# Sub layer of the one-expert blocks: 512 tokens moving past stationary weights

### What is the reference?

```python
x = x + lora(x, A[lang], B[lang]) + emb[lang][:, None, :]
# hidden 1024, common and expert low-rank parts, relu between
x = x + ffn(x, wi, wo, common, experts[expert])
# the sub layer: W is [8, 256, 256], bias [8, 256]
x = x + einsum('bnh,boh->bno', x, W[expert]) + bias[expert][:, None, :]
# the profile layer
z = relu(einsum('bsh,bhk->bsk', x, down_w[profile]) + down_b[profile])
y = x + einsum('bsk,bkh->bsh', z, up_w[profile]) + up_b[profile]
x = x + layernorm(y) * ln_g[profile] + ln_b[profile]
```

### What does the change do?

In the nine one-expert blocks (`pure`) the block's sub table, high and low part, is copied by DMA into `sub_w` while the block before it is worked on. TensorE holds 128x128 pieces of it and moves all 512 tokens past them, for both output halves. The stationary data of the copied high and low tokens (`x2p`) is not made; the block's high and low parts stand in `x1p`. ScalarE evicts the result with a bias column, once in full and once as the high part for the down layer; VectorE makes the low part. Transposes make token rows only for the residual that the profile layer adds. The bias columns are made once, in the front, by four small matmuls. Some tables share memory, and the steps up to 9 are written out in place of the first two turns of the loop. The other seven blocks keep the old form.

```diff
+            def load_sub(blk):
+                if not pure(blk):
+                    return
+                e = expert_ids(mybir.EngineType.SP, blk * BR, 1)[0]
+                if first_block(blk):
+                    wait_chunk(sp, SUB_CHUNKS[-1])
+                    sp.wait_ge(factor_split, 4)
+                else:
+                    sp.wait_ge(x3_psum, 2 * blk)
+                for part in range(2):
+                    w = f32(w_sub[:, part, :]).rearrange("p (k e o) -> p k e o", k=KD, e=EXPERTS)
+                    sp.dma_start(f32(sub_w[:, part, :]).rearrange("p (k o) -> p k o", k=KD),
+                                 w[:, :, bass.ds(e, 1), :].rearrange("p k a o -> p k (a o)")).then_inc(sub_landed, 16)
...
+            def sub_columns():
+                for k in range(KD):
+                    last = nc.tensor.matmul(count_bank[:, k * PURE:(k + 1) * PURE], sub_rows[:, k * P:(k + 1) * P], hot_b[:, :],
+                                            start=True, stop=True)
+                last.then_inc(sub_psum, 1)
...
+            def x3_pure(blk, par):
+                pe.wait_ge(sub_landed, 32 * (blk + 1))
+                for o in range(KD):
+                    for k in range(KD):
+                        if o == 0:
+                            pe.wait_ge(x2_lo, 2 * blk + k + 1)
+                        last = mm3(pure_x3_bank[o][:, :],
+                                   lambda part: sub_w[:, part, k * D + o * P:k * D + (o + 1) * P],
+                                   lambda part: x1p[:, par, part, k, :], k == 0, k == KD - 1)
+                    last.then_inc(x3_psum, 1)
+
+            def rows_pure(blk, half, par):
+                pe.wait_ge(x3_cols, 2 * blk + 2)
+                for t in range(PAIRS):
+                    at = (half * PAIRS + t) * P
+                    for k in range(KD):
+                        last = nc.tensor.transpose(pure_rows_bank[half][:, t * D + k * P:t * D + (k + 1) * P],
+                                                   x1[:, par, k, at:at + P], ident[:, :])
+                last.then_inc(x3t_psum, 1)
...
-                    x3_of(blk_t, 0, experts_of(blk_t, 0))
+                    if not pure(blk_t):
+                        x3_of(blk_t, 0, experts_of(blk_t, 0))
                 outputs(n, par, 1)
+                if tail and pure(blk_t):
+                    x3_pure(blk_t, 1 - par)
                 hidden(n, par, 3)
                 if tail:
                     pe.wait_ge(y_rows, 2 * blk_t)
-                    x3t(blk_t, 0)
+                    if pure(blk_t):
+                        rows_pure(blk_t, 0, 1 - par)
+                    else:
+                        x3t(blk_t, 0)
                 outputs(n, par, 2)
                 if tail:
                     ps = z_of(blk_t, 0)
                 hidden(n, par, 4)
...
                 if tail:
                     pe.wait_ge(zt_biased, 2 * blk_t + 1)
-                    x3_of(blk_t, 1, es)
+                    if pure(blk_t):
+                        rows_pure(blk_t, 1, 1 - par)
+                    else:
+                        x3_of(blk_t, 1, es)
                     y_of(blk_t, 0, ps)
                 hidden(n, par, 5)
                 outputs(n, par, 4)
                 if tail:
                     pe.wait_ge(y_rows, 2 * blk_t + 1)
-                    x3t(blk_t, 1)
+                    if pure(blk_t):
+                        pe.wait_ge(x3_rows, 2 * blk_t + 2)
+                    else:
+                        x3t(blk_t, 1)
...
+            def x2_pure(blk, par):
+                for k in range(KD):
+                    act.wait_ge(x2_full, 2 * blk + k + 1)
+                    copy(x1p[:, par, 0, k, :], x1[:, par, k, :]).then_inc(x2_hi, 1)
+
+            def x3_pure(blk, par):
+
+                if first_block(blk):
+                    act.wait_ge(sub_cols_made, 1)
+                for o in range(KD):
+                    act.wait_ge(x3_psum, 2 * blk + o + 1)
+                    bias = sub_cols[:, o, blk:blk + 1]
+                    nc.scalar.activation(x1[:, par, o, :], pure_x3_bank[o][:, :], ACT.Identity, bias=bias).then_inc(x3_cols, 1)
+                    if o == 0:
+                        act.wait_ge(z_psum, 2 * blk)
+                    nc.scalar.activation(by_half[:, :, o, :, 0, :],
+                                         pure_x3_bank[o][:, :].rearrange("p (h r c) -> p h r c", h=2, c=SEQ),
+                                         ACT.Identity, bias=bias).then_inc(x3t_hi, 1)
+
+            def rows_pure(blk, half):
+                if not first_block(blk):
+                    act.wait_ge(out_rows, 2 * blk - 1 + half)
+                act.wait_ge(x3t_psum, 2 * blk + half + 1)
+                copy(x3[:, half, :], pure_rows_bank[half][:, :]).then_inc(x3_rows, 1)
...
+            def x2lo_pure(blk, par):
+                for k in range(KD):
+                    dve.wait_ge(x2_hi, 2 * blk + k + 1)
+                    V.tensor_tensor(x1p[:, par, 1, k, :], x1[:, par, k, :], f32(x1p[:, par, 0, k, :]),
+                                    ALU.subtract).then_inc(x2_lo, 1)
+
+            def x3lo_pure(blk, par):
+                for k in range(KD):
+                    dve.wait_ge(x3_cols, 2 * blk + k + 1)
+                    dve.wait_ge(x3t_hi, 2 * blk + k + 1)
+                    V.tensor_tensor(by_half[:, :, k, :, 1, :], x1[:, par, k, :].rearrange("p (h r c) -> p h r c", h=2, c=SEQ),
+                                    f32(by_half[:, :, k, :, 0, :]), ALU.subtract).then_inc(x3t_lo, 1)
```

More of the change, by code:

```diff
@@ L103, in build @@
         id_col = sb("id_col", [P, 4])
-        seq = sb("seq", [P, P])
-        ones = sb("ones", [P, P])
         hot_e = sb("hot_e", [P, EXPERTS])
@@ L120, in build @@
         found = sb("found", [P, 5, EXPERTS])
-        listed = sb("listed", [P, 4 * FIRST])
         hots = sb("hots", [EXPERTS, 2, FIRST])
-        emb = sb("emb", [LANGS, D])
         affine = sb("affine", [P, 3])
@@ L127, in build @@
         mask = sb("mask", [P, 2, ROWS])
-        down_bias = sb("down_bias", [PROFILES, BOTTLE])
         row_cols = sb("row_cols", [P, KD + 1, ROWS])
@@ L142, in build @@
         hp = sb("hp", [P, 2, 2, BT], F32R)
-        x2p = sb("x2p", [P, KD * PAIRS * 4 * SEQ], F32R)
+        parts = sb("parts", [P, 2, KD * HR * 2 * SEQ], F32R)
+        x2p = parts[:, 0, :]
         x3lo = sb("x3lo", [P, PAIRS * D])
-        x3p = sb("x3p", [P, KD, HR, 2, SEQ], F32R)
+        hot_b = sb("hot_b", [EXPERTS, PURE])
+        sub_cols = sb("sub_cols", [P, KD, PURE])
         zpad = sb("zpad", [P, 2, HR * P], F32R)
@@ L149, in build @@
         sub_bias = sb("sub_bias", [P, PAIRS, D])
+        sub_w = sb("sub_w", [P, 2, KD * D], F32R)
+        flat_bias = sub_bias[:, :, :].rearrange("p t c -> p (t c)")
+        emb, down_bias, seq = flat_bias[0:LANGS, 0:D], flat_bias[0:PROFILES, D:D + BOTTLE], flat_bias[:, D + BOTTLE:]
+        ones, listed = x3lo[:, 0:P], x3lo[:, P:P + 4 * FIRST]
         adds = sb("adds", [P, PAIRS, ADDS])
@@ L168, in build @@
         small_src, cb_i_src = t2f[0:C, 0:2 * D], x1[0:C, 1, :, :].rearrange("r k t -> r (k t)")
-        ca_o_src = [t[0:C, :, :].rearrange("r t c -> r (t c)") for t in (gains, sub_bias)]
+        ca_o_src = [gains[0:C, :, :].rearrange("r t c -> r (t c)"), x1[0:C, 0, 1, :]]
         small, cb_i = w_up[0:C, 0, 0:2 * D], w_up[0:C, 1, 0:F]
@@ L179, in build @@
         x2p_own = [v.rearrange("p (k t b c) -> p k t b c", k=KD, t=PAIRS, b=4)
-                   for v in (x2p[:, :], x1p[:, 0, 0, :, :].rearrange("p k t -> p (k t)"))]
+                   for v in (x2p, x1p[:, 0, 0, :, :].rearrange("p k t -> p (k t)"))]
         zpads = [zpad[:, :, :],
@@ L184, in build @@
         zb_of_own = [v[:, 0:HT] for v in z_of_own]
-        x3p_own = [x3p[:, :, :, :, :],
+        sub_rows = tf[0:EXPERTS, 0:D]
+        by_half = parts[:, :, :].rearrange("p h (k r s c) -> p h k r s c", k=KD, r=HR, s=2)
+        x3p_pure = [by_half[:, half, :, :, :, :] for half in range(2)]
+        x3p_own = [x3p_pure[1],
                    w_wi[:, 0, 0:KD * HR * P].rearrange("p (k r s c) -> p k r s c", k=KD, r=HR, s=2)]
@@ L198, in build @@
         x3_bank, last_x3_bank = [(banks[5], banks[7]), (banks[7], banks[6])], [(banks[5], banks[7]), (banks[6], banks[4])]
+        pure_x3_bank, pure_rows_bank = [banks[5], banks[7]], [banks[6], banks[7]]
         x3t_bank, last_x3t_bank = [banks[6], banks[5]], [banks[5], banks[6]]
@@ L236, in build @@
         x3_psum, x3_moved, x3_biased, x3_rows = sem("x3_psum"), sem("x3_moved"), sem("x3_biased"), sem("x3_rows")
+        sub_landed, sub_psum, sub_cols_made, x3_cols = sem("sub_landed"), sem("sub_psum"), sem("sub_cols_made"), sem("x3_cols")
         x3t_psum, x3t_hi, x3t_lo = sem("x3t_psum"), sem("x3t_hi"), sem("x3t_lo")
@@ L395, in first_block, with pure, mixed_halves @@
             return isinstance(n, int) and n == 0
+        def pure(blk):
+            return isinstance(blk, int) and 0 <= blk < PURE
+        def mixed_halves(blk, half):
```

(102 more changed lines are left out.)

### What does the profiler show before the change?

How to read it: one execution, slowest core, us unless ns; L and a number is a source line. 1 busy time by engine, 2 the same in 40 slices (tenths; PEclk the granted TensorE clock), 3 DMA queues, 4 the chain that set the end, 5 groups by cost and what they waited for, 6 DMA issues and landing times.

```text
span 785.9 us, 14375 instructions
## 1 busy us (share of the span) xinstructions
PE 718.9 (91%) x3616; PEld 581.7 (74%) x3617; DVE 494.7 (63%) x910; ACT 301.6 (38%) x553; POOL 349.9 (45%) x486
## 2 busy tenths in 40 slices
PE   1688799999999999999999999999999999999962
PEld 1466687877878787887878787887878787877852
DVE  5567566666666657566666657565666657565553
ACT  4144333333343344334343344334343344333331
POOL 3788884634334153434335153434335153432343
PEclk9989999999999999999999999999999999999986
DMA  7954633525152432525252432526152433423231
GB/s 240 298 150 125 133 82 92 130 64 157 46 143 61 122 96 85 136 58 147 62 142 66 121 97 86 135 58 164 44 140 64 128 89 92 129 54 92 64 91 27
DMA packets 108648, 84.71 MB, mean 108 GB/s; under 512 B 54572, under 2 KB 95544, under 8 KB 108472
## 3 DMA queue, kind: packets, MB, share of 16 engines
q1 hardware_dynamic: 62712, 63.56, 28.9%
q10 hardware_dynamic: 45888, 20.59, 11.0%
HBM read 71.12 MB, written 12.32 MB: 106 GB/s over the span
## 4 chain that ended last, share of the span: by engine, by line
PE 68%; DVE 13%; issue 6%; POOL 4%; ACT 3%; DMA 3%; SPq 2%; ACTq 0%; DVEq 0%; POOLq 0%
PE bank L548 11%; PE bank L549 11%; PE bank L553 11%; PE bank L710 8%; PE bank L635 6%; PE bank L734 4%; PE bank L616 3%; PE bank L742 2%; DVE x L1315 2%; PE bank L691 2%; PE bank L687 2%; PE bank L688 2%; DVE x2p L1320 2%; PE bank L659 2%; PE bank L671 2%
## 5 line engine op out<-in xcount | busy, mean ns | idle before, releaser
L1287 DVE SCALAR_TENSOR_TENSOR hp<-bank,hp 128x512 fp32r<-128x512 f32 x128 | 87.6, 687 | 52.5 <-ACT hp L931 51.8
L931 ACT ACTIVATE hp<-bank 128x512 fp32r<-128x512 f32 x128 | 75.8, 594 | 113.5 <-PE bank L616 86.7
L1665 POOL TENSOR_TENSOR y<-x,adds 128x512 f32<-128x512 f32 x31 | 40.2, 1298 | 145.6 <-DVE x L1342 137.3
L548 PE MATMUL bank<-x1p,w_wi 128*128 128x512 f32 x256 | 103.9, 406 | 0.0
L549 PE MATMUL bank<-x1p,w_wi 128*128 128x512 f32 x256 | 102.1, 399 | 0.0
L553 PE MATMUL bank<-x1p,w_wi 128*128 128x512 f32 x256 | 102.0, 398 | 0.0
L549 PE MATMUL bank<-hp,w_wo 128*128 128x512 f32 x256 | 100.6, 393 | 0.0
L553 PE MATMUL bank<-hp,w_wo 128*128 128x512 f32 x256 | 100.5, 393 | 0.0
L548 PE MATMUL bank<-hp,w_wo 128*128 128x512 f32 x256 | 100.5, 393 | 0.0
L635 PE MATMUL bank<-hp,w_a 128*128 128x512 f32 x252 | 83.5, 412 | 0.8 <-DVE x L1315 0.6
L710 PEld LDWEIGHTS bank<-w_sub,x2p 128*128 128x128 f32 x496 | 65.2, 192 | 17.5 <-issue 15.9
(11 more groups left out here) (237 smaller groups left out, 1434.8 us busy)
## 6 DMA issues: line engine op xcount, KB each, us to landing
adds<-in_prof_adds SPq DMA_DIRECT2D x124, 128.0 KB, 2.9
w_a<-a_tables ACTq DMA_DIRECT2D x30, 320.0 KB, 4.4
w_b<-b_tables ACTq DMA_DIRECT2D x120, 80.0 KB, 2.4
out_rows<-y SPq DMA_DIRECT2D x128, 64.0 KB, 2.0
x_in<-in_x_rows SPq DMA_DIRECT2D x124, 64.0 KB, 1.9
sub_bias<-in_sub_b SPq DMA_DIRECT2D x124, 64.0 KB, 2.7
gains<-in_prof_g SPq DMA_DIRECT2D x124, 64.0 KB, 2.7
y<-in_weights SPq DMA_DIRECT2D x5, 512.0 KB, 4.5
```

Of the source, the lines that this page charges most:

```text
L548: nc.tensor.matmul(bank, w(0), x(0), start=first, stop=False)
L931: nc.scalar.activation(hp[:, m % 2, 0, :], h_bank[m % 2][:, :], ACT.Relu).then_inc(h_hi, 1)
L1287: V.scalar_tensor_tensor(out=hp[:, m % 2, 1, :], in0=h_bank[m % 2][:, :], scalar=0.0, in1=f32(hp[:, m % 2, 0, :]), op0=ALU.max, op1=ALU.su ...
L1665: G.tensor_tensor(y[:, half, :].rearrange("p (t c) -> p t c", c=D), x3v, bases_of[own][:, :, 0:D], ALU.add).then_inc(y_base, 1)
```

### How fast was the old version?

| what | value |
|---|---|
| median of 3 runs | 786.37 us (785.95 to 788.94) |
| the profiled execution | 787.67 us, span 785.9 us |
| granted TensorE clock, mean of the span | 0.98 |
| TensorE matmul busy | 718.9 us (91%) |
| TensorE weight load busy | 581.7 us (74%) |
| VectorE busy | 494.7 us (63%) |
| ScalarE busy | 301.6 us (38%) |
| GpSimd busy | 349.9 us (45%) |
| the chain that ended last | PE 68%, DVE 13%, issue 6%, POOL 4%, ACT 3%, DMA 3% |

### Faster or slower?

The edit saved 2.2% of the run time.

The changed kernel takes 769.06 us (median of 4 runs, 768.65 to 769.38) against 786.62 us (785.95 to 788.94): a ratio of 0.9776, 95% interval 0.9755 to 0.9796. That is 17.6 us less.

The account below looks back on a forecast made before the run. TensorE was taken to set the pace, pausing only at the first half of the sub layer; 786.4 - 18 (9 x 2.0) + 1.5 gave about 770 us, between 763 and 779 us.

Parts of the forecast that it names:

- Fewer columns: Sub layer, one-expert blocks: 12 matmuls of 512 columns, 2.8 us, replace two halves that held TensorE 4.76 us per block.
- The pause: First half of old sub layer: TensorE's 0.47 us wait for VectorE's low parts goes, new sub layer standing one output step later.
- The shorter chain behind the sub layer: After the sub layer: two ScalarE evictions fit in 1.4 us of matmuls; one, about 0.8 us, fits in 1.6 us before transposes.
- waits of 2.5 us per block: Rival, chain from columns over ScalarE to transposes, VectorE, down layer: nine blocks lose 9 x 0.5 us, about 791 us; slower 0.06.
- the 0.594 us allowed: ScalarE's evictions of the new sub layer: 0.594 us assumed for each 128x512.
- VectorE's relief: VectorE, with SyncE, was said to lose work; the forecast gave this no time of its own.
- the sum: Nine one-expert blocks: 9 x 2.0 = 18 us off TensorE's path, 1.5 us taken back, giving about 770 us.
- The 1.5 us taken back: Loss allowed for start-up (four more small matmuls, an eviction and a load in the serial front) and for new waits.
- 2.0 us: Each of nine one-expert blocks: TensorE time expected to go, all of it on its path.

### Why was the prediction right?

The main cause: in the nine one-expert blocks TensorE sets the pace, and the sub layer now holds it for 2.79 us per block, in place of 4.76 us in the block that the prediction read, 4.46 to 4.70 us in seven others and 3.66 us in the first. That block took 44.25 us and takes 42.13 us, the six periods of the mixed blocks take 260.24 us in place of 260.80 us, and the whole went from 786.62 to 769.06 us. The prediction was 770 us.

**Fewer columns: right, 0.9 us per block.** Before, 32 matmuls of 256 columns followed each other at about 0.115 us (16 in 1.83 us where nothing held them up); now there are 12 of 512 at 0.233 us. A column costs about the same either way, and there are 2048 fewer. When four 512-column matmuls were added back in each block, the nine blocks took 8.35 us longer, close to the 8.4 us that the columns come to. The Trainium skill, page "TensorE: Matmul & The Clock Gate", section "Back-to-back issue gap", has a table of isolated gaps with 262 cycles for 256 columns and 518 for 512, at 2.4 GHz an estimate of 0.109 and 0.216 us; the trace is close to both, 5 to 8% above. The 131 ns that the same section gives for a sustained stream at 512 columns is not what these traces show.

**The pause: right in size for the block that was read, 1.1 us, but only part of its reason.** It was 0.64 us without a matmul ahead of the first half (0.47 us of it a wait for VectorE's low parts), 0.28 us in which that half ran slower than 16 x 0.115 us, and 0.16 us more in the second half. In the seven other blocks behind the first it was 0.8 to 1.0 us, and the first block had none. The prediction said that it goes because the sub layer stands one output step later. By the trace that place would be enough: VectorE's low parts are done at 305.37 us and TensorE comes at 306.58 us; no run has the later place with both halves awaited together, so this is argued and not shown. The place is not needed: with the new sub layer back in the old place the kernel took 771.61 us and TensorE lost 0.1 us in most blocks, because VectorE now releases each feature half by itself. Where the place was the old one and both halves were awaited together, the time was 777.49 us (ratio to the kernel before 0.9889 against 0.9793) and a wait of 0.63 us returned. Nor is the later place open to the old form: with the old first half moved one output step later the kernel before took 788.25 us against 787.85 us, since its rows pass ScalarE and two sums of VectorE before the transposes, and TensorE waited 0.94 us there.

**The shorter chain behind the sub layer: right.** The prediction feared waits of 2.5 us per block from columns over ScalarE to the transposes. ScalarE's evictions with a bias took 0.68 us, more than the 0.594 us allowed, but the last that the transposes need ended 0.75 us before TensorE came.

**VectorE's relief: rightly left out of the sum.** VectorE is busy 34.7 us less. Seven operations of 0.7 us with one input in PSUM, put back in each of four blocks, left the time at 770.89 us and those blocks at 42.1 to 42.5 us. But it isn't free room for any operation: eight with both inputs in SBUF, put back in the same blocks, brought the kernel to 786.31 us, because three of them overlapped GpSimd's work and took 5.45 us, and TensorE waited 2.87 us behind them in each block, after which it ran at the lower clock for a while in two of the four.

**The 1.5 us taken back: about the right sum, the wrong place.** The front shows no cost. The four small matmuls run while TensorE waits for other work, and its first pair of the first block comes at 84.48 us against 85.26 us; in the six traces with the new front it comes at 84.35 to 87.31 us, in the two with the old one at 85.26 and 87.29 us.

```profile
14.76 0.95 PE L615 MATMUL bank<-hot_b,tf 8*128 8x9 f32 x4
20.88 1.22 PE L625 MATMUL bank<-w_up 96*128 96x512 f32 x2 [5.17 <-DVE w_up L1560]
```

What fell short was the first one-expert block, which gained 0.66 us instead of 2.0 us. The old kernel had no pause at the sub layer there, so 0.87 us were to be had (3.66 against 2.79 us), and TensorE now waits for GpSimd's low part of the next block's input, which stands behind the sorting work in GpSimd's list:

```profile
109.84 0.47 PE L580 MATMUL bank<-x1p,w_small 128*128 128x512 f32 x1 [0.91 <-POOL x1p L1788]
```

Nor can the 0.66 us be put down to the change: before, TensorE's granted clock was 0.51 at the start of that block (85.3 to 88.8 us, after a wait of 3.04 us), after it was 1.00 (84.5 to 88.0 us). The same matmuls took 3.75 us before (85.26 to 89.01 us) and 2.39 us after (84.48 to 86.87 us), 1.36 us that belong to the clock; without them, an estimate from these rows, the block would have lost about 0.7 us.

The other eight gained 15.70 us, 1.96 us each. The spans of the two traces differ by 18.3 us: 0.78 us up to the first block's pair, 16.36 us in the nine blocks, 0.56 us in the mixed ones and 0.6 us behind the last pair.

**What the sum left out: two terms that nearly cancel, which is luck.** The prediction held that TensorE pauses only at the sub layer. It also paused at the first half's down layer: in the block that was read its eight matmuls started 0.32 us after the one before and held TensorE for 1.16 us (322.46 to 323.62 us); now it is 0.24 and 0.94 us (313.32 to 314.26 us), and the nine blocks gain 0.3 to 0.5 us each. Before, then after:

```profile
322.46 1.32 PE L734 MATMUL bank<-w_down,x3p 128*128 x8
```

```profile
313.32 1.10 PE L795 MATMUL bank<-w_down,parts 128*128 x8
```

Against that, every 512-column matmul of the changed kernel takes a little longer: between 220 and 485 us, at a granted clock of 1.00, starts that follow each other undisturbed lie 0.2301 us apart before and 0.2333 us after. The mixed blocks show the same, as do all five variants of the changed kernel (0.2334 to 0.2335 us), but not the kernel before with its sub layer moved (0.2301 us). Over the 136 such matmuls that a one-expert block has outside the sub layer that is about 0.4 us per block lost. Its cause was not traced.

### What carries over to other kernels?

Where TensorE sets the pace, count the columns that move. A shape in which many tokens move past stationary weights can need fewer than one that packs half-filled rows, and the difference is paid in full if the new evictions fit into the matmuls behind them. When a wait goes away, test its place and the size of its release apart: here the release by halves sufficed by itself. Before comparing two stretches, look at the granted clock of each. Work moved to an engine with room must also be of a kind that its neighbour's work doesn't block.

### What was not expected?

VectorE operations with both inputs in SBUF stretch when GpSimd works. In the changed kernel the two low parts ahead of the sub layer take 2.58 us beside GpSimd's sum (which itself takes 1.62 in place of 1.29 us); alone one takes 0.68 us:

```profile
302.79 2.58 DVE L1450 TENSOR_TENSOR x1p<-x,x1p 128x512 fp32r<-128x512 f32 x2
```

```profile
303.19 1.62 POOL L1833 TENSOR_TENSOR y<-y,x 128x512 f32<-128x512 f32 x1
```

The old wait came about in the same way, as far as the rows show: the two low parts ahead of the old sub layer took 1.61 us beside GpSimd's sum and 0.76 us in the second half, where GpSimd was idle. The difference of 0.85 us is more than the 0.47 us that TensorE waited; no run moved GpSimd's sum to test it.

```profile
312.57 1.61 DVE L1320 TENSOR_TENSOR x2p<-x,x2p 128x256 fp32r<-128x256 f32 x2 [0.79 <-ACT x2p L903]
322.85 0.76 DVE L1320 TENSOR_TENSOR x2p<-x,x2p 128x256 fp32r<-128x256 f32 x2 [0.65 <-ACT x2p L903]
```

```profile
312.28 1.30 POOL L1688 TENSOR_TENSOR y<-y,x 128x512 f32<-128x512 f32 x1
```

The Trainium skill, page "SBUF — State Buffer", section "SBUF: two separate sides", says that such a VectorE operation and a GpSimd one that reads SBUF exclude each other for a whole instruction. The traces agree: 5.45 us for three operations with two SBUF inputs beside GpSimd's, and about 0.7 us each with one input in PSUM.
